# Expert layers: token numbers kept by ScalarE, indirect row transfers one block nearer to the roots on GpSimd

### What is the reference?

```python
logits = einsum('btc,ec->bte', layernorm(x), Wr) + br
mask   = (softmax(logits) > 0.5)              # at most one of 8 experts for a token
x      = x + 0.5 * einsum('bted,bte->btd', einsum('btc,edc->bted', layernorm(x), We) + be, mask)
```

### What does the change do?

In the routing loop GpSimd sends block n-2 behind the roots of block n in place of block n-3. In the slot loop the copy of the token numbers moves from GpSimd (one slot ahead of its transfer) to ScalarE (behind its own copy of the high part).

```diff
-                for n in range(NBLK + 3):
+                for n in range(NBLK + 2):
                     if n < NBLK:
                         rstds(n)
-                    if n == 2:
+                    if n == 1:
                         pool.wait_ge(*f.at("ids", 1))
-                    if n >= 3:
-                        scatter(n - 3)
+                    if n >= 2:
+                        scatter(n - 2)
                 ready()
 
-                def keep_token(k):
-                    pool.wait_ge(*f.at("row_in", 16 * (k // IN_RING + 1), k % IN_RING))
-                    pool.tensor_copy(tok[:, k:k + 1], xs[:, k % IN_RING, IDENT:XW].bitcast(U32)).then_inc(f["tok"], 1)
-
-                keep_token(0)
                 for k in range(NSLOT):
                     r = k % OUT_RING
-                    if k + 1 < NSLOT:
-                        keep_token(k + 1)
                     pool.wait_ge(*f.at("tok", k + 1))
                     pool.wait_ge(*f.at("y", k + 1))
                     pool.indirect_dma_start(
@@ ScalarE, end of the loop over slots
                     act.copy(xnT[:, u, 0, :, :], psum[:, 4 + u, 0:E].rearrange("p (k m) -> p k m", k=KT)
                              ).then_inc(f["high"], 1)
+                    act.wait_ge(*f.at("row_in", 16 * (k // IN_RING + 1), k % IN_RING))
+                    act.copy(tok[:, k:k + 1], xs[:, k % IN_RING, IDENT:XW].bitcast(U32)).then_inc(f["tok"], 1)
```

### What did one profiled run look like?

How to read it: one execution, slowest core, us unless ns; L and a number is a source line. 1 busy time by engine, 2 the same in 40 slices (tenths; PEclk the granted TensorE clock), 3 DMA queues, 4 the chain that set the end, 5 groups by cost and what they waited for, 6 DMA issues and landing times. The chain is left out here.

```text
span 1410.9 us, 24282 instructions
## 1 busy us (share of the span) xinstructions
PE 1205.2 (85%) x7888; PEld 633.4 (45%) x7888; DVE 1019.5 (72%) x2824; ACT 671.6 (48%) x945; POOL 291.1 (21%) x412
## 2 busy tenths in 40 slices
PE   6648488869899999999999999999999999669376
PEld 5536244434444444444444444443444443448365
DVE  5837476569788888888888888888888760127465
ACT  2212042310566666666666666666666668212021
POOL 4748365520000000000000000000000000235667
PEclk9999776765798999999999999999999989995588
DMA  9277366980800440440440440440440000570364
GB/s 334 45 174 183 100 221 213 263 225 1 125 7 5 59 75 6 57 77 5 58 77 6 58 76 6 59 75 6 56 78 6 9 5 5 156 206 8 72 191 113
DMA packets 113152, 123.35 MB, mean 87 GB/s; under 512 B 50586, under 2 KB 85599, under 8 KB 108744
## 3 DMA queue, kind: packets, MB, share of 16 engines
q1 hardware_dynamic: 104168, 120.03, 36.9%
q0 software_dynamic: 8864, 1.81, 0.7%
HBM read 81.32 MB, written 69.25 MB: 107 GB/s over the span
## 5 line engine op out<-in xcount | busy, mean ns | idle before, releaser
L891 ACT ACTIVATE prob<-psum 128x1024 f32<-128x1024 f32 (+3 forms) x640 | 541.9, 896 | 284.3 <-PE psum L1089 162.1
L1394 DVE TENSOR_REDUCE pmax<-psum 128x1 f32<-128x512 f32 x768 | 489.0, 685 | 55.0 <-PE psum L1067 52.2
L1067 PE MATMUL psum<-ks,qs 48*128 48x512 f32 (+3 forms) x1280 | 465.0, 479 | 34.5 <-DMA ks<-k_d 11.9
L1067 PEld LDWEIGHTS psum<-ks,qs 48*128 48x128 f32 x1280 | 204.6, 195 | 351.6 <-DVE pmax L1394 197.0
L1089 PE MATMUL psum<-qs,ks 50*128 50x512 f32 (+3 forms) x1280 | 318.7, 405 | 11.3 <-ACT prob L891 10.3
L1110 PE MATMUL psum<-prob,vg 128*32 128x512 f32 (+3 forms) x2560 | 313.1, 563 | 0.0
L1396 DVE CUSTOM_DVE_ANT_0 unread_max<-psum,mask_q 128x128 bf16<-128x128 f32 (+3 forms) x512 | 230.7, 486 | 40.3 <-PE psum L1067 38.5
L1089 PEld LDWEIGHTS psum<-qs,ks 50*128 50x128 f32 x1280 | 167.0, 192 | 40.4 <-ACT prob L891 35.1
L798 POOL TENSOR_TENSOR mhl<-nmax,mhl 128x16 f32<-128x16 f32 x32 | 7.0, 220 | 860.7 <-DVE mhl L1406 860.7
L1096 PE MATMUL psum<-mask_k,ident_b 64*128 64x128 bf16 (+1 forms) x1024 | 96.0, 212 | 0.0
L843 ACT CAST xnT<-psum 128x256 fp32r<-128x256 f32 x78 | 29.1, 373 | 132.5 <-PE psum L979 130.3
(11 more groups left out here) (127 smaller groups left out, 1043.4 us busy)
## 6 DMA issues: line engine op xcount, KB each, us to landing
xs<-xr_d SPq DMA_DIRECT2D x78, 256.5 KB
qs<-q_d SPq DMA_DIRECT2D x48, 256.0 KB, 8.3
ks<-k_d SPq DMA_DIRECT2D x48, 256.0 KB, 18.0
xt<-x_d SPq DMA_DIRECT2D x64, 128.0 KB, 3.2
v_d<-vt SPq DMA_DIRECT2D x32, 256.0 KB, 3.3
q_d<-part SPq DMA_DIRECT2D x32, 256.0 KB, 3.2
k_d<-part SPq DMA_DIRECT2D x32, 256.0 KB, 3.4
vg<-v_d SPq DMA_DIRECT2D x8, 1024.0 KB, 21.1
```

What stands on the lines that cost most here:

```text
L891: act.activation(prob[:, n % NPB, 2 * p:2 * p + 2, c0:BLK], psum[:, 2 * p:2 * p + 2, c0:BLK], ACT.Exp, scale=SCALE).then_inc(c_exp, 1)
L1067: pe.matmul(psum[:, shared_bank(slot), 0:width], qs[z][p0:p0 + ROWS, h // 2, q0:q0 + P], ks[z][p0:p0 + ROWS, h // 2, c * BLK:c * BLK + wid ...
L1394: dve.reduce_max(top, psum[:, shared_bank(slot), 0:width], AX_X).then_inc(c_mxread, 1)
```

### What were the times without the change?

| | before |
|---|---|
| median of 3 runs | 1403.73 us (1397.73 to 1411.7) |
| profiled execution, its own time | 1412.67 us |
| its span | 1410.9 us |
| routing, first layer: addition of eps of block 0 to 7 starts | 8.98 to 54.30 us |
| first and last transfer to `xr_d`, first layer (start) | 27.16 and 75.21 us |
| first load of a slot's rows (issue), first and second layer | 85.66 and 1341.35 us |
| VectorE's `yt` (L1284) in the chain of waits, successive slots | 1377.10, 1378.47, 1379.86 us |
| GpSimd busy, 110 to 150 us / 1346 to 1368 us | 34.83 of 40 / 16.33 of 22 us |
| ScalarE busy, the same | 8.95 of 40 / 5.60 of 22 us |

### What was expected?

The prediction took GpSimd to bound the kernel ahead of the slots and to set the first layer's slot pace. It summed 1403.7 + 19.7 - 3.5 = 1419.9, taken as 1420 us, range 1410 to 1429.

### Faster or slower?

The kernel now needs 1.9% more time.

| | before | after |
|---|---|---|
| median | 1404.63 us (4 runs) | 1437.39 us (4 runs) |
| ratio after/before, 95% interval | | 1.019 [1.0151, 1.023] |
| profiled execution, its own time / its span | 1412.67 / 1410.9 us | 1438.39 / 1436.7 us |
| first layer, roots of block 2 to roots of block 7 | 34.4 us | 66.68 - 19.97 = 46.7 us |
| second layer, the same | 31.9 us | 1336.83 - 1290.83 = 46.0 us |

The change made the kernel slower, by 1.9% (the two medians alone lie 2.3% apart, 32.8 us; single runs of the kernel before lie 14 us apart). The two stretches of roots took 12.4 and 14.1 us more, 26.5 us together, which covers the whole difference of the spans of the two profiled executions (25.8 us). The slots took what they took before, 55.6 for 55.7 and 54.9 for 54.6 us.

The account below looks back on a forecast made before the run.

Parts of the forecast that it names:

- the mechanism of the loss: Routing, both expert layers: sending block n-2 makes GpSimd wait about 2.0 us each turn for places written behind block n's normalising.
- the gain that I set against it: Slots: GpSimd loses a copy of 0.2 to 0.4 us; 2.5 us given back in the first layer, 1 in the second.
- the last roots set the start of the slots: End of routing: counts, table, zero rows and slots follow the last roots, 11.1 and 8.6 us later, all on the path.
- fewer transfers afterwards bring nothing: Behind the last roots: fewer transfers left gain nothing, since the zero rows land after them anyway.
- GpSimd bounded routing before: Ahead of the slots, both expert layers: block n-3's transfers on GpSimd stand between the roots of successive blocks.
- the length of a turn: Routing: 1.35 for the roots, 2.2 until the places, some 5.0 for four transfers, 8.6 us; five turns, 43 us.
- my 19.7: Routing loss: last roots 11.1 and 8.6 us later in the two layers, +19.7 us in all.
- the floor I named: Slots: below GpSimd's pace of 1.47 and 1.44 us a slot stands VectorE's own 1.40 us.
- The strongest way to the other side that I named: Slots: GpSimd at 1.28 us, VectorE about 1.3, gaining 6 and 5 us; about 1412 us; chance of within 1% 0.35.
- the base: Whole kernel: the time before the change, 1403.7 us, to which the forecast added its terms.
- both terms: Whole kernel: the routing loss of +19.7 us and the slots' gain of 3.5 us.
- ScalarE's copy costs nothing: Slots: ScalarE has about 1 us idle in each slot, so the copy moved there costs it nothing.

### Why was the prediction wrong?

I forecast 1420 us, 1410 to 1429, and slower by over 1% with a chance of 0.62. The direction and the mechanism of the loss held; its size did not, and the gain that I set against it did not come: the kernel took 1437.39 us, above the range.

**The main cause.** A turn is the time from one block's roots on GpSimd (its addition of eps) to the next block's. Sending block n-2 behind the roots of block n makes GpSimd wait for places that VectorE writes only behind the normalising of block n, and the roots of block n+1 wait behind the transfers. In the changed kernel the first transfers of 12 of 16 blocks waited, about 3 us each and 36.0 us in all, where none waited before, and the turns took 9.2 us in place of 6.6 (second layer) and 7.0 (first layer). Block 2's turn, which had no transfers before and took 5.74 us, took 9.7 us in the first layer and 9.2 us in the second. With the transfers' order changed alone the kernel took 25.2 us more, the whole loss; with the order kept changed but the places written ahead of the wait for the roots it took only 7.5 us more, so some 18 us of the loss are the wait; about 6 us of the rest lie in block 2's turn, which now has four transfers in each layer. That the last roots set the start of the slots and that fewer transfers afterwards bring nothing was right: the last roots of the second layer came 25.8 us later and so did the last transfer, 1429.6 for 1403.8 us. That GpSimd bounded routing before was right for the second layer; in the first, GpSimd waited another 0.21 us for VectorE's statistics in each of the turns of 7.0 us, so the two shared it.

**The first step that missed: the length of a turn.** I made it 1.35 for the roots, 2.2 until the places and some 5.0 for the transfers, 8.6 us. It took 9.2. Roots and places were right to 0.03 us; missing were the 0.81 us between the places and the first transfer's start, for which I had about 0.15, since before the first transfer followed the roots in 0.20 us. But there nothing was waited for. With the places moved ahead of the normalising, and so 1.3 us less long waited for, the distance was 0.81 us again and the second layer's turn 7.9 us; with the places ahead of the wait for the roots it was 0.82 us even where GpSimd stood idle for only 0.33 us. So it runs from the input's arrival, whatever the length of the wait, and is hidden only where the input is there 0.6 us or more before GpSimd is free (an estimate, 0.81 - 0.20). The kernel before showed it outside of routing, in the second layer's first slot:

```profile
1347.90 0.42 DVE L1284 SCALAR_TENSOR_TENSOR yt<-psum,xb 128x256 f32<-128x256 f32 x1
1349.18 0.99 POOL L755 DMA_INDIRECT out_dram<-yt,tok  x1 [3.30 <-DVE yt L1284]
```

The result was ready at 1347.90 + 0.42 = 1348.32 and the transfer started at 1349.18, 0.86 us later. The Trainium skill's "Perfetto Trace Analysis", in its section "DMA Instruction — SWDGE (GPSIMD)", places behind the satisfied semaphores of a GpSimd transfer a move into the queues of GpSimd's processors (DSPs) and a wait there, ahead of the descriptors. The trace agrees in so far as 0.81 us lie between the places and the transfer's row; what fills them it does not show. Five turns and two layers make 6 of the 6.8 us that my 19.7 were short of the 26.5 (12.4 + 14.1) measured in the two stretches of roots.

**A smaller one: the first layer.** I took every turn as 8.6 us; the first with transfers took 9.69 us in the first layer, and the others 9.2 to 9.3. About 1 us of the first layer's 12.4 came back before its slots, whose transfers began 11.4 us later.

**The second step that missed: 3.5 us given back in the slots.** GpSimd was busy for 34.83 of 40 us, and I took that for the pace of the first layer. With the copy moved to ScalarE alone the kernel was 1.0009 [0.9975, 1.0044] of the kernel before, a slot 1.45 and 1.44 us against 1.47 and 1.44. The copy's time turned into idle time: between transfers GpSimd has 0.16 us beside a copy and 0.30 to 0.34 without, and the transfer itself shows a median of 1.08 and 1.05 us where it had 0.985 and 1.033. GpSimd did not pace the slots, it followed: without the copy the transfer started 0.83 to 0.88 us behind VectorE's result in 67 of 78 slots, close to the start-up found in routing, and in the kernel before, with the copy, in most slots of the second layer too. VectorE in its turn waited for a landed transfer only once in the kernel before, 0.3 us. VectorE's own 1.40 us, the floor I named, is not the floor either: with its register load taken out (one fixed bias for all slots, a part of the computation left out) the kernel stayed at 1.0005 [0.997, 1.004], and VectorE waited 0.3 us for ScalarE in most slots. What is left is the ring over TensorE, whose turning and products fill all but 0.2 us of a slot of 1.37 to 1.40 us. That TensorE, or its ring with ScalarE and VectorE, sets the pace is read from rows and was not tried. The strongest way to the other side that I named, GpSimd at 1.28 us with VectorE behind it, did not come.

**What was no step of the mechanism: the base.** With both terms as measured my sum would have been 1403.7 + 25.8 = 1429.5 us, still 8 us below 1437.39. The 1403.7 us were a median of three runs between 1397.73 and 1411.7; the profiled execution took 1412.67 us, and 19 later runs of the same kernel had a median of 1410.63 us. The attention between the layers, which the change leaves alone, took from 1120.8 to 1133.3 us in the profiled executions of the two kernels and of four variants (from the last `yt` transfer of the first layer to block 2's addition of eps in the second). So part of the distance from 1420 to 1437.39 us is scatter, and the loss itself is better read from the 25.2 us of the order changed alone and the 25.8 us of the spans than from the two medians.

That ScalarE's copy costs nothing was right: it took 0.19 us, in about 1 us of idle time.

### What carries over to other kernels?

Before work is moved nearer to its source on an in-order engine, write down what its input waits for: if the input is made behind something that the same engine produces in the same turn, the move closes a ring, and every turn pays the whole way round, with the start-up of whatever stands behind the wait. Take that start-up from a place in the trace where the same kind of instruction did wait, not from one where it followed its predecessor. And an engine that is busy 87% of the time, as GpSimd was in the first layer's slots with VectorE at 70% and TensorE at 77%, has not been shown to be the pace: here taking a copy off it only made its gaps longer. Look for a fixed distance from its input's end to its own start, slot after slot; such an engine follows, though the profile calls the gap "issue".

### What did the runs show of the hardware?

- An indirect transfer on GpSimd starts 0.81 us behind the VectorE result that released it, after 0.33, 1.69 or 2.98 us of idle time alike (0.83 to 0.88 us in the slots, 0.97 us for the first block of the kernel); where its input is there earlier, it starts 0.20 us behind a vector operation of GpSimd and 0.30 us behind another transfer. The Trainium skill's "Perfetto Trace Analysis", in its section "DMA Instruction — SWDGE (GPSIMD)", says that the shown end is the end of the descriptors and not of the data; the trace agrees: each row takes about 0.97 us, and the data of the routing transfers landed 2.1 us or more from their issue.
- The first transfer behind the roots, which ran beside VectorE's normalising, took 1.16 us in the second layer of the kernel before; in its first layer, where VectorE was splitting weights before it normalised, three of them took 1.47 us. The three other transfers of a block took 0.97 us. Why was not tried.
